# A vision tower block on one core: fp32 projections from high and low halves, or native in row pairs

## The chip, the cores and the metric

The kernel runs on one core of a Trainium2 chip. The metric is the device time of one execution in microseconds (us). Besides DMA the core has five engines: TensorE (PE: matmuls, and PEld, its weight loads), VectorE (DVE), ScalarE (ACT), GpSimd (POOL) and SyncE (SP, which here only issues DMAs). Each runs its own list of instructions in the order in which it is written; semaphores join them.

## The reference

```python
# x (4, 64, 56, 56); h becomes (4, 3137, 64), its first token the class token
h = window_attention(x)      # xt @ w1.T + b1, 8 heads of 8, 4x4 windows, shifted, + pos_emb,
                             # masks, softmax, @ V, then @ w2.T + b2
h = concatenate([cls_tok, h], axis=1)
# retention
X = layernorm(h);  Q = rope(X @ W_Q);  K = rope(X @ W_K);  V = X @ W_V
h = h + (einsum('bqd,bkd->bqk', Q, K) * D) @ V      # D[n,m] = GAMMA**(n-m) for n >= m, else 0
# mixture of 16 experts, the best two of each token
x = layernorm(h);  gate_logits = x @ gate_w + gate_b
topk_w = softmax(top 2 of gate_logits)
h_e = relu(x @ w1[e] + b1[e]);  out_e = h_e @ w2[e] + b2[e]
y = x + sum of topk_w * out_e over the two experts
h = h + layernorm(y) * gamma + beta
```

All is fp32. A token has 64 numbers, an expert 128 hidden ones.

## The kernel before

**Tiles.** An image is cut into 7 blocks of 8 rows, 448 tokens each (`BT`); 4 images make 28 blocks, and block 0 is the class token (width 112). A block is 4 chunks of 112 tokens (`CT`) where tokens lie on partitions, or 448 columns where features do. The experts are computed densely: every expert for every token, scaled by a gate that is zero for all but two.

**Order.** The work is a software pipeline written out by hand. `slot(s)` is run 35 times on every engine; each stage has a number in `PE_AT`, `ACT_AT`, `DVE_AT`, `POOL_AT`, `SP_AT`. That number modulo 128 (`STEPS`) is its place within a slot, and divided by 128 it says how many slots late its block is. So in one slot an engine works on some six blocks. The numbers set the order only; the waits are on semaphores. `free(...)` waits for whoever read the PSUM bank last. There are 5 shared banks (`BANK`), two for the up projections (`up_ps`), one in which the experts' outputs are summed (`down_ps`).

**How fp32 is multiplied.** Some products are plain fp32 matmuls: the scores (L508), the values (L544), the output projection (L557), the retention's scores and its near and far parts (L634, L672, L683), the experts' down projections (L757). Each leaves two records in the trace. The projections of 64 inputs are done otherwise: the operand is stacked as a high half (rounded to fp32r) and a low half (the rest) on 128 partitions, and multiplied by the high and the low part of the weights, in type fp32r, one record each. For that, before every such product one engine copies (rounding) and another subtracts: x by `w_split` on ACT (L816) and POOL (L1323), the normed tokens by `r_evac_xn` (L900) and `r_low_xn` (L1128), the experts' input by `r_evac_x2` (L942) and `r_low_x2` (L1207). Where the weights' parts stand beside one another (v L495, retention v L609, gates L703) the two halves of the result are added by DVE (L1085, L1148, L1218 and L1219). The parts of the weights are made at the start by DVE (`set_up_window`, `set_up_retention`, `set_up_experts`).

**Shapes on the array.** A matmul uses all 128 rows and columns of TensorE, or part: two outputs of 64 columns beside each other (values, retention state L654, down: a "couple" of experts), four of 32 (L508), or two sets of 64 rows (L634, L638, L683: chunks 0 and 1 in rows 0 to 63, chunks 2 and 3 in rows 64 to 127). I call these full, column, quarter and row shape.

**An expert.** `e_up` (L750) makes 128x448 in `up_ps[e % 2]`. For nine experts DVE takes it out with maximum, and times the gate, in one instruction (L1255); for seven ACT applies the relu (L968) and POOL multiplies by the gate (L1402). `e_down` (L757) adds a couple's products to `down_ps`, which `e_open` (L740) has opened with the bias rows. `e_total` copies it, `e_fold` (L772) turns it to tokens with a stacked identity and so adds its two halves.

Of the kernel before, what the change touches and what calls it, by code (L numbers as in the profile page):

```python
# [24 lines left out]
CT = 2 * SIDE  # L25
# [19 lines left out]
ACT_AT = dict(x=162, k=175, q=190, v=236, exp=292, probs=311, values=336, out=372, norm1=395, xn=419,  # L45
              move_k=450, kt=504, rv=425, norm2=549, x2=556, exp_gate=591, gates=640, relu=(678, 686, 692, 703,
              749, 773, 785), total=811, norm3=851)
DVE_AT = dict(v=224, rv=440, softmax=236, normalise=269, stats1=347, xn=396, rotate=400, mask=473, state=489,
              residual=507, stats2=520, x2=536, top=576, ids=588, inverse=590, gated=(654, 663, 676, 715, 722,
              734, 755, 778, 779), added=803, stats3=808)  # L50
POOL_AT = dict(x=167, shift=208, normalise=297, root1=325, rotate=429, root2=509, base=642, diff=560,
               denominator=566, gates=575, gated=(682, 683, 701, 713, 715, 728, 766), root3=815, finish=835)
SP_AT = dict(x=186, k=185, v_out=229, v=262, gates_out=612, gates=(616, 628, 659, 688), store=832)
BANK = dict(qk=2, v=4, scores=1, probs=0, values=0, out=3, xn=0, rq=0, rk=3, rv=1, state=3, ret_a=2, x2=4,
            gate=3, turned=0, fold=3, rscores_a=2, rscores_b=1, ret_b=0)
SLOTS_MORE = 6
# [12 lines left out]
    "experts": (("w_up", 128, (EXPERTS, FF)), ("b_up", FF, (EXPERTS,)), ("w_down", FF, (EXPERTS, EMB)),  # L69
# [28 lines left out]
def build_tower(nc, I, y, v_hbm, gates_hbm):  # L98
    ctx = ExitStack()
    with ctx:  # L100
# [19 lines left out]
        qk_raw = views["w_qk"]  # L120

        qk_w = [sb(f"qk_w{s}", [128, 2, EMB], F32R) for s in "hl"]
        v_raw = views["w_v"]
        v_w = sb("v_w", [128, 2, EMB], F32R)
# [6 lines left out]
        r_raw = views["w_ret"]  # L131
        r_w = [sb(f"r_w{s}", [128, 4, EMB], F32R) for s in "hl"]
        rv_w = sb("rv_w", [128, 2, EMB], F32R)
# [4 lines left out]
        gate_raw = views["w_gate"]  # L138

        gate_w = sb("gate_w", [128, 2, EXPERTS], F32R)  # L140
        gate_bias = views["b_gate"]
        expert_ids = views["expert_ids"]
        up_raw = views["w_up"]
        up_w = [sb(f"up_w{s}", [128, EXPERTS, FF], F32R) for s in "hl"]
# [8 lines left out]
        fold_w = sb("fold_w", [128, EMB])  # L153
# [6 lines left out]
        x_in = sb("x_in", [128, BT])  # L160
        x_split = sb("x_split", [128, BT], F32R)
# [23 lines left out]
        xn_split = sb("xn_split", [128, BT], F32R)  # L185
# [12 lines left out]
        gate_part = sb("gate_part", [CT, CHUNKS, EXPERTS])  # L198
# [13 lines left out]
        x2_split = [sb(f"x2_split{i}", [128, BT], F32R) for i in range(2)]  # L212
# [22 lines left out]
        x_loaded = sem("x_loaded")  # L235
        x_high = sem("x_high")
        x_ready = sem("x_ready")
# [4 lines left out]
        v_high = sem("v_high")  # L242
# [22 lines left out]
        xn_high = sem("xn_high")  # L265
        xn_split_ready = sem("xn_split_ready")
        rqk_done = sem("rqk_done")
        rv_done = sem("rv_done")
        v2_high = sem("v2_high")
# [10 lines left out]
        ret_done = sem("ret_done")  # L280
        h2_ready = sem("h2_ready")
# [3 lines left out]
        x2_high = sem("x2_high")  # L285
        x2_split_ready = sem("x2_split_ready")
        gl_done = sem("gl_done")
        chain_top = sem("chain_top")
# [20 lines left out]
        moe_folded = sem("moe_folded")  # L309
        moe_added = sem("moe_added")  # L310
# [58 lines left out]
        SETUP_WINDOW, SETUP_RETENTION, SETUP_EXPERTS, SETUP_BIAS = 8, 15, 18 + DVE_EXPERTS, 21 + DVE_EXPERTS  # L369
# [10 lines left out]
        def _(sp):  # L380
            def load_x(n):

                for half in (0, 64):
                    sp.dma_start(x_in[half:half + 64, :],
                                 I["x"][n - 1]).then_inc(x_loaded, 16)
# [7 lines left out]
            def load_next_x(n):  # L393
                if n == LAST:
                    return
                sp.wait_ge(x_ready, n)
                load_x(n + 1)

            def w_expand_k(n):
                if n >= 2:  # L400
                    sp.wait_ge(s_done, n - 1)
                else:
                    sp.wait_ge(filled, FILLED_HEADS)
                sp.wait_ge(k_copied, 2 * n)
                for h in range(HEADS):
                    sp.dma_start(k_heads[h:128:HEADS, h].rearrange("p w q -> p (w q)"),
                                 k_sb[h:128:HEADS, :]).then_inc(k_heads_in, 16)
# [65 lines left out]
        def _(pe):  # L473
# [3 lines left out]
            def w_project_qk(n):  # L477

                pe.wait_ge(x_ready, n)
                if n == 1:  # L480
                    pe.wait_ge(setup, SETUP_WINDOW)
                free(pe, n, ((h2_ready,), 3, 0, 1), ((k_dec_ready,), 3, 0, 1), ((q_ready,), 1, 1, 2))
                out = bank[BANK["qk"]]
                for s in range(2):
                    last = mm(out[:, 0:BT], qk_w[s][:].rearrange("p a b -> p (a b)"), x_split[:], start=(s == 0), stop=(s == 1))  # L485
                last.then_inc(qk_done, 1)

            def w_project_v(n):
                pe.wait_ge(x_ready, n)
                if n == 1:  # L490
                    pe.wait_ge(setup, SETUP_WINDOW)
                free(pe, n, ((x2_split_ready,), 3, 0, 1), ((v_copied,), 1, 1, 1))
                out = bank[BANK["v"]]
                for t in range(4):
                    last = mm(out[0:CT, t * 128:(t + 1) * 128], x_split[:, t * CT:(t + 1) * CT],  # L495
                              v_w[:].rearrange("p s n -> p (s n)"), start=True, stop=True)
                last.then_inc(v_done, 1)

            def w_scores(n):
# [3 lines left out]
                free(pe, n, ((k_dec_ready,), 2, 0, 1), ((v2_ready,), 2, 0, 1), ((max_ready,), 1, 1, 1))  # L503
# [8 lines left out]
            def w_turn_probs(n):  # L512
                pe.wait_ge(probs_ready, n)
                free(pe, n, ((rot_ready,), 1, 0, 1),
                     ((xn_split_ready,), 1, 0, 1),
                     ((h2_ready,), 2, 0, 1),
                     ((gates_split_ready,), 3, 0, 1),
                     ((att_t_ready,), 1, 1, 2),
# [7 lines left out]
            def w_values(n, wr):  # L526

                if wr == 0:
                    pe.wait_ge(probs_t_ready, n)
                    pe.wait_ge(v_heads_in, 16 * HEADS * n)  # L530
                    free(pe, n, ((probs_t_ready,), 0, 1, 1),
                     ((rot_ready,), 1, 0, 1),
                     ((xn_split_ready,), 1, 0, 1),
                     ((h2_ready,), 2, 0, 1),
                     ((gates_split_ready,), 3, 0, 1),
# [12 lines left out]
            def w_project_out(n):  # L548
                pe.wait_ge(att_t_ready, 2 * n)
                free(pe, n, ((top_ready,), 2, 0, 1),  # L550
                     ((moe_added,), 4, 0, 1),
                     ((rot_ready,), 1, 0, 1),
                     ((chain_state,), 2, 0, 3),
# [15 lines left out]
            def r_turn_xn(n):  # L569
                if n == 0:  # L570
                    pe.wait_ge(loaded["window"], 16)
                pe.wait_ge(xn_ready, n + 1)
                free(pe, n, ((h2_ready,), 1, 0, 1),
                     ((gates_split_ready,), 2, 0, 1),
                     ((att_t_ready,), 0, 1, 2),
                     ((probs_t_ready,), 0, 1, 1),
                     ((rot_ready,), 1, 0, 1),
                     ((xn_split_ready,), 1, 0, 1))
# [953 lines left out]
```

## Time and profile before

| | |
|---|---|
| median of 3 runs | 786.04 us |
| lowest and highest of them | 785.93 and 796.1 us |
| the profiled execution | 793.38 us |
| its span on the core | 791.6 us |
| busy PE, PEld, DVE, ACT, POOL | 747.7, 536.3, 499.1, 512.7, 596.1 us |

The span is from the first instruction to the last, the time is what the device reports around it. Busy time of PE is a union of modelled intervals: a matmul's record is longer than the time after which the next may start, so for PE the distance between starts is the better measure. The granted clock is a share of 2.4 GHz.

### The profile page before, as it was taken

To read this page: it belongs to the slowest core of one execution; us is meant where nothing else is said; L and a number is where in the kernel's file an instruction comes from. 1 tells how busy PE (TensorE), PEld (TensorE's weight loads), DVE (VectorE), ACT (ScalarE), POOL (GpSimd) and SP (SyncE) were. 2 spreads that over 40 slices of the span, in tenths; PEclk is the share of its full clock that TensorE was granted. 3 is DMA by queue.
4 is the path that set the end of the run, shared out by engine and by line. 5 is a ranking of instruction groups with operands and counts; after the bars stand their busy time and mean duration, and the time that the engine had idled before them with its cause. 6 is when DMAs were issued, how large, how long until landed. Compare 5 with 4: busy or idle time off the path is not lost.

```text
span 791.6 us, 20903 instructions
## 1 busy us (share of the span) xinstructions
PE 747.7 (94%) x6836; PEld 536.3 (68%) x6836; DVE 499.1 (63%) x1487; ACT 512.7 (65%) x1168; POOL 596.1 (75%) x973
## 2 busy tenths in 40 slices
PE   2668999999999999999999999999999999999995
PEld 1558877776777777776776767776777767766542
DVE  3255576676666676676766776676766766676542
ACT  2345577667777677666777677776777677765542
POOL 4234587888778887788878887788878887787774
PEclk9995799999999999999999999999999999999998
DMA  2514475675556645565546644665546645465550
GB/s 74 140 33 100 120 240 168 217 224 143 194 144 203 216 131 164 174 209 174 173 130 204 203 139 159 184 204 165 181 129 210 208 130 178 152 199 194 192 195 13
DMA packets 153131, 130.82 MB, mean 165 GB/s; under 512 B 126656, under 2 KB 137408, under 8 KB 152896
## 3 DMA queue, kind: packets, MB, share of 16 engines
q1 hardware_dynamic: 153024, 129.49, 52.8%
q8 instruction: 56, 0.92, 0.5%
q14 instruction: 51, 0.42, 0.2%
HBM read 118.97 MB, written 7.26 MB: 159 GB/s over the span
## 4 chain that ended last, share of the span: by engine, by line
PE 89%; POOL 3%; issue 3%; DVE 1%; SPq 1%; ACT 1%; DMA 1%; POOLq 0%; DVEq 0%; ACTq 0%
PE up L750 25%; PE down L757 23%; PE bank L544 6%; PE bank L508 4%; PE bank L557 3%; PE bank L565 3%; PE bank L672 3%; PE bank L598 3%; PE bank L772 3%; PE bank L634 2%; PE bank L683 2%; PE down L740 2%; PE bank L485 2%; PE bank L522 1%; PE bank L495 1%
## 5 line engine op out<-in xcount | busy, mean ns | idle before, releaser
L1255 DVE SCALAR_TENSOR_TENSOR hidden<-up,up_bias_neg,gate_rows 128x448 f32<-128x448 f32 (+1 forms) x261 | 174.2, 668 | 150.6 <-PE up L750 141.5
L1402 POOL TENSOR_TENSOR hidden<-hidden,gate_rows 128x448 f32<-128x448 f32 (+1 forms) x203 | 225.4, 1118 | 51.7 <-ACT hidden L968 49.8
L757 PE MATMUL down<-hidden,packed_experts 128*64 128x448 f32 (+1 forms) x928 | 201.8, 546 | 0.0
L750 PE MATMUL up<-x_split,up_wh 128*128 128x448 f32 (+1 forms) x464 | 189.4, 408 | 1.4 <-DVE hidden L1255 1.1
L968 ACT ACTIVATE hidden<-up,packed_experts 128x448 f32<-128x448 f32 (+1 forms) x203 | 126.0, 621 | 87.1 <-PE up L750 83.6
L750 PE MATMUL up<-x_split,up_wl 128*128 128x448 f32 (+1 forms) x464 | 169.9, 366 | 0.0
L750 PEld LDWEIGHTS up<-x_split,up_wh 128*128 128x128 f32 x464 | 89.2, 192 | 68.3 <-issue 58.1
L757 PEld LDWEIGHTS down<-hidden,packed_experts 128*64 128x64 f32 x928 | 54.0, 137 | 59.1 <-issue 45.8
L1356 POOL TENSOR_TENSOR rstd<-var_eps,half_power 112x4 f32<-112x4 f32 (+1 forms) x87 | 87.1, 1001 | 6.8
L750 PEld LDWEIGHTS up<-x_split,up_wl 128*128 128x128 f32 x464 | 89.5, 193 | 3.5
L887 ACT ACTIVATE x<-h,shift,rstd 112x128 f32<-112x128 f32 x113 | 46.7, 483 | 18.1 <-POOL shift L1357 18.1
L544 PEld LDWEIGHTS bank<-probs_t,v_heads 128*64 128x64 f32 x1568 | 50.8, 144 | 9.3 <-issue 7.7
L1354 POOL TENSOR_TENSOR moments<-stats,moment_scale 112x8 f32<-112x8 f32 (+1 forms) x87 | 17.9, 205 | 51.9 <-DVE stats L1116 51.8
L544 PE MATMUL bank<-probs_t,v_heads 128*64 128x16 f32 x1568 | 53.5, 214 | 1.2 <-ACT probs_t L864 0.8
L887 ACT ACTIVATE xn<-h,shift,rstd 112x128 f32<-112x128 f32 x113 | 46.7, 483 | 6.3 <-POOL shift L1357 4.1
L1329 POOL TENSOR_TENSOR shifted<-logits,row_max 128x512 f32<-128x512 f32 x28 | 30.8, 1099 | 18.7 <-DVE row_max L1097 18.7
L887 ACT ACTIVATE normed<-res,shift,rstd 112x64 f32<-112x64 f32 x113 | 40.6, 429 | 5.4 <-POOL shift L1357 4.7
L508 PE MATMUL bank<-k_heads,q_zero 128*32 128x128 f32 x896 | 33.5, 295 | 10.3 <-DMA k_heads<-k_sb 6.6
L900 ACT ACTIVATE xn_split<-bank 128x448 fp32r<-128x448 f32 (+1 forms) x29 | 15.5, 535 | 41.9 <-PE bank L565 41.9
L1116 DVE BATCH_NORM_STATS2 stats<-h 112x6 f32<-112x128 f32 x114 | 28.2, 288 | 22.0 <-ACT h L880 21.0
L974 ACT ACTIVATE total<-down 128x448 f32<-128x448 f32 (+1 forms) x29 | 15.5, 535 | 34.2 <-PE down L757 34.2
L1175 DVE SCALAR_TENSOR_TENSOR state<-state,bank 64x64 f32<-64x64 f32 x108 | 23.7, 219 | 19.0 <-PE bank L654 16.1
(150 smaller groups left out, 1526.9 us busy)
## 6 DMA issues: line engine op xcount, KB each, us to landing
gate_rows<-gates_hbm SPq DMA_DIRECT2D x112, 896.0 KB, 6.1
x_in<-in_x SPq DMA_DIRECT2D x56, 112.0 KB, 2.7
k_heads<-k_sb SPq DMA_DIRECT2D x224, 14.0 KB, 2.3
v_heads<-v_hbm SPq DMA_DIRECT2D x224, 14.0 KB, 4.4
v_hbm<-v_tok SPq DMA_DIRECT2D x28, 112.0 KB, 2.4
rotary<-in_rotary SPq DMA_DIRECT2D x7, 448.0 KB, 4.0
out_y<-h SPq DMA_DIRECT2D x28, 112.0 KB, 2.0
packed_experts<-in_experts SPq DMA_DIRECT2D x1, 1640.0 KB, 8.4
```

The lines of the kernel that those rows point to most:

```text
L508: last = mm(out[32 * c:32 * c + 32, g * 128:(g + 1) * 128], q_zero[:, p].rearrange("p w q -> p (w q)"), k_heads[:, :, p], start=True, stop ...
L544: last = mm(out, v_heads[:, k, 2 * odd + wr].rearrange("p h d -> p (h d)"), probs_t[:, col:col + QUERIES], start=True, stop=True)
L557: last = mm(out[0:CT, c * EMB:(c + 1) * EMB], att_t[:, c * CT:(c + 1) * CT], out_w[:], start=True, stop=True)
L750: last = mm(up_ps[e % 2][:, 0:width(n)], up_w[s][:, e], x2_split[n % 2][:, 0:width(n)], start=(s == 0), stop=(s == 1))
L757: last = mm(down_ps[64 * half:64 * half + 64, 0:width(n)], down_w[:, e], hidden[:, (EXPERTS * n + e) % HIDDEN_BUFS, 0:width(n)], start=Fal ...
L887: last = A(out[:, c], broadcast(src[:, c], 1, 2) if twice else src[:, c], ACT.Identity, bias=shift[k][:, c:c + 1], scale=rstd[k][:, c:c + 1])
L968: A(hidden[:, (EXPERTS * n + e) % HIDDEN_BUFS, 0:width(n)], up_ps[e % 2][:, 0:width(n)], ACT.Relu, bias=up_bias[:, e:e + 1]).then_inc(relu ...
L1116: ins = dve.bn_stats(stats[k][:, 2 * i:2 * i + 2].rearrange("p c s -> p (c s)"), pair)
L1255: dve.scalar_tensor_tensor(hidden[:, (EXPERTS * n + e) % HIDDEN_BUFS, 0:w], up_ps[e % 2][:, 0:w], up_bias_neg[:, e:e + 1], gate_rows[:, e, ...
L1329: TT(shifted[:], logits[:], broadcast(row_max[:], 3, QUERIES), ALU.subtract).then_inc(shifted_ready, 1)
L1356: ch(TT(rstd[k][:, 0:C], var_eps[k][:, 0:C], half_power[:, 0:C], ALU.pow))
L1402: TT(middle, middle, gate_rows[:, e, 0:w], ALU.mult).then_inc(gated_pool, 1)
```

## The change

1. The high and low parts are gone. q and k of a block (64 inputs, in rows 0 to 63) and v (rows 64 to 127), the retention's q and k, its v, the gates, and the up projections are native fp32 matmuls of 64 rows, two of them in the two row halves of the array and in two PSUM banks. The experts' up weights lie with the even expert in rows 0 to 63 and the odd one in rows 64 to 127, so `e_up` does a couple, after both banks are free. The splitting and adding instructions on ACT, DVE and POOL fall away, and so do the DVE casts of the weights.
2. The near part of the retention is cut by keys, 0 to 63 and 64 to 111, into two banks; the residual then takes two additions in a chain.
3. `e_fold` transposes 128 columns of each chunk instead of multiplying by a stacked identity; DVE then adds the two halves (two chained additions).
4. At the start: half of block 1's `k_heads` copies are issued by ACT, the bias matmul covers 9 experts instead of 16 and comes after the gate projection, x is double buffered, and loaded a block ahead.
5. All orders (`*_AT`), the banks and their `free` lists are new. Nine experts stay on DVE, and the output projection stays one matmul of 65 rows per chunk.

```diff
-PE_AT = dict(qk=192, v=227, scores=266, probs=348, values=(364, 365), out=379, xn=407, rqk=428, rv=431,
-             rscores=502, state=520, near=523, far=531, x2=567, gate=608, turned=644, open=714, up=(671, 686,
-             696, 701, 717, 720, 741, 743, 753, 757, 769, 770, 780, 786, 789, 792), down=(750, 751, 773, 788,
-             797, 798, 819, 820), fold=835)
+PE_AT = dict(qkv=15, scores=112, probs=159, values=(186, 188), out=193, xn=245, rqk=255, rv=254, rscores=319,
+             state=344, near=360, far=365, x2=394, gate=400, turned=482, open=560, up=(524, 538, 561, 573, 583,
+             613, 627, 637), down=(576, 588, 606, 628, 630, 649, 660, 664), fold=678)
...
+DVE_AT = dict(softmax=107, normalise=146, stats1=219, rotate=272, mask=323, state=349, residual=357, stats2=359,
+              top=415, ids=428, inverse=432, gated=(538, 545, 555, 559, 596, 609, 618, 637, 641), added=675,
+              stats3=680)
...
+                mm(bank[BANK["qk"]][:, 0:BT], qk_w[0:64].rearrange("p a b -> p (a b)"), x_in[n % 2][0:64, :],
+                   start=True, stop=True).then_inc(qk_done, 1)
                 for t in range(4):
-                    last = mm(out[0:CT, t * 128:(t + 1) * 128], x_split[:, t * CT:(t + 1) * CT],
-                              v_w[:].rearrange("p s n -> p (s n)"), start=True, stop=True)
+                    last = mm(bank[BANK["v"]][0:CT, t * EMB:(t + 1) * EMB], x_in[n % 2][64:128, t * CT:(t + 1) * CT],
+                              v_w[64:128, :], start=True, stop=True)
...
                 for k, out in ((0, bank[BANK["rq"]]), (1, bank[BANK["rk"]])):
-                    for s in range(2):
-                        last = mm(out[:, 0:width(n)], r_w[s][:, 2 * k:2 * k + 2].rearrange("p a b -> p (a b)"),
-                                  xn_split[:, 0:width(n)], start=(s == 0), stop=(s == 1))
+                    rows = slice(64 * k, 64 * k + 64)
+                    last = mm(out[:, 0:width(n)], r_w[rows, 2 * k:2 * k + 2].rearrange("p a b -> p (a b)"),
+                              xn_t[rows, 0:width(n)], start=True, stop=True)
...
                 for c in range(chunks(n)):
-                    last = mm(bank[BANK["ret_b" if c // 2 else "ret_a"]][0:CT, (c % 2) * EMB:(c % 2 + 1) * EMB],
-                              att[:, c], v2[:, c], start=(c % 2 == 0), stop=(n == 0))
+                    for side, rows in (("a", slice(0, 64)), ("b", slice(64, CT))):
+                        last = mm(bank[BANK["ret_" + side]][0:CT, c * EMB:(c + 1) * EMB], att[rows, c], v2[rows, c],
+                                  start=(c == 0), stop=(n == 0))
...
-                for e in range(EXPERTS):
+                for e in GATED:
...
-            def e_up(n, e):
-                if e == 0:
-                    pe.wait_ge(x2_split_ready, n + 1)
-                if e >= 2:
-                    pe.wait_ge(*taken(n, e - 2))
-                elif n:
-                    pe.wait_ge(*taken(n - 1, e - 2 + EXPERTS))
-                for s in range(2):
-                    last = mm(up_ps[e % 2][:, 0:width(n)], up_w[s][:, e], x2_split[n % 2][:, 0:width(n)], start=(s == 0), stop=(s == 1))
-                last.then_inc(up_done, 1)
+            def e_up(n, j):
+
+
+                if j == 0:
+                    pe.wait_ge(x2_t_ready, n + 1)
+                for half in range(2):
+                    if j:
+                        pe.wait_ge(*taken(n, 2 * j - 2 + half))
+                    elif n:
+                        pe.wait_ge(*taken(n - 1, EXPERTS - 2 + half))
+                for half in range(2):
+                    rows = slice(64 * half, 64 * half + 64)
+                    mm(up_ps[half][:, 0:width(n)], up_w[rows, j], x2_t[n % 2][rows, 0:width(n)],
+                       start=True, stop=True).then_inc(up_done, 1)
...
-                    last = mm(out[0:CT, c * EMB:(c + 1) * EMB], total[:, c * CT:(c + 1) * CT], fold_w[:], start=True, stop=True)
+                    last = pe.transpose(out[0:CT, c * 128:(c + 1) * 128], total[:, c * CT:(c + 1) * CT], ident[:])
...
-            def w_split(n):
-                pool.wait_ge(x_high, n)
-                TT(x_split[0:64, :], x_in[0:64, :], x_split[0:64, :].bitcast(F32), ALU.subtract).then_inc(x_ready, 1)
...
-            def r_low_x2(n):
-                if n == 0:
-                    e_bias()
-                dve.wait_ge(x2_high, n + 1)
-                TT(x2_split[n % 2][64:128, 0:width(n)], bank[BANK["x2"]][64:128, 0:width(n)],
-                   x2_split[n % 2][64:128, 0:width(n)].bitcast(F32), ALU.subtract).then_inc(x2_split_ready, 1)
```

## Rows read from the trace of the kernel before

**Rows 1.** Windows: length, busy (records) of PE, PEld, DVE, ACT, POOL, clock, DMA

```profile
0.00:60.00 60.00, 30.20 (x298) 25.57 (x298) 23.84 (x72) 20.65 (x49) 22.18 (x50) 0.99 0.31 82
240.00:360.00 120.00, 120.00 (x1123) 85.28 (x1122) 81.20 (x243) 85.56 (x195) 98.06 (x158) 1.00 0.59 179
```

**Rows 2.** Timeline of PE, two folds ten blocks apart: start, length, line, tiles, records

```profile
401.12 0.91 PE L772 MATMUL bank<-fold_w,total 128*112 128x64 f32 x8
...
654.12 0.91 PE L772 MATMUL bank<-fold_w,total 128*112 128x64 f32 x8
```

**Rows 3.** Timeline of PE, the stretch behind the first fold, all in full shape

```profile
401.84 0.45 PE L740 MATMUL down<-gates_split,b_wh 128*128 128x448 f32 x1
...
402.33 0.36 PE L750 MATMUL up<-x_split,up_wh 128*128 128x448 f32 x1
...
403.15 0.60 PE L522 MATMUL bank<-packed_window,probs_n 128*128 128x128 f32 x4
403.50 0.56 PE L703 MATMUL bank<-gate_w,x_split 128*112 128x32 f32 x4
403.91 0.59 PE L495 MATMUL bank<-v_w,x_split 128*112 128x128 f32 x4
404.33 0.42 PE L750 MATMUL up<-x_split,up_wh 128*128 128x448 f32 x1
```

**Rows 4.** Timeline of PE, down couples in column shape between up projections in full shape

```profile
416.95 0.97 PE L757 MATMUL down<-hidden,packed_experts 128*64 128x448 f32 x4
417.85 0.47 PE L750 MATMUL up<-x_split,up_wh 128*128 128x448 f32 x1
418.16 0.36 PE L750 MATMUL up<-x_split,up_wl 128*128 128x448 f32 x1
418.36 0.55 PE L565 MATMUL bank<-packed_window,xn 112*128 112x112 f32 x4
...
419.26 1.72 PE L757 MATMUL down<-hidden,packed_experts 128*64 128x448 f32 x8
420.92 0.47 PE L750 MATMUL up<-x_split,up_wh 128*128 128x448 f32 x1
```

**Rows 5.** Timeline of PE, from full shape to the retention's scores in row shape

```profile
409.30 0.37 PE L750 MATMUL up<-x_split,up_wl 128*128 128x448 f32 x1
409.60 0.35 PE L634 MATMUL bank<-qk_rot,crossed 64*112 64x112 f32 x1
409.60 0.35 PE L634 MATMUL bank<-crossed,qk_rot 64*112 64x112 f32 x1
409.78 0.26 PE L634 MATMUL bank<-qk_rot,crossed 64*112 64x112 f32 x1
...
409.88 0.26 PE L634 MATMUL bank<-qk_rot,crossed 64*112 64x112 f32 x1
```

**Rows 6.** Timeline of PE, the near part

```profile
414.61 1.00 PE L672 MATMUL bank<-v,att 112*112 112x64 f32 x8
415.42 0.45 PE L750 MATMUL up<-x_split,up_wh 128*128 128x448 f32 x1
```

**Rows 7.** Groups by line and form: busy, mean ns | idle before, and what ended it

```profile
L1255 DVE SCALAR_TENSOR_TENSOR hidden<-up,up_bias_neg,gate_rows 128x448 f32<-128x448 f32 x252 | 171.2, 680 | 145.5 <-PE up L750 136.4 <-DMA gate_rows<-gates_hbm 5.0
```

**Rows 8.** The same view for POOL, one line

```profile
L1323 POOL TENSOR_TENSOR x_split<-x_in,x_split 64x448 fp32r<-64x448 f32 x28 | 31.9, 1140 | 0.4 <-ACT x_split L816 0.4
```

**Rows 9.** The chain that ended last, in its first 110 us: start, length, what

```profile
10.02 0.56 SPq L406
...
39.15 1.13 DVE up_wh L1061
...
41.91 2.30 DVE up_wl L1026
...
47.79 3.55 PE down L728 x32
```

**Rows 10.** The clock granted to TensorE in 40 slices of the span, in tenths

```profile
PEclk9995799999999999999999999999999999999998
```

More of the change, by code:

```diff
@@ L48 @@
[L48 to L53, printed above, removed]
@@ new lines @@
+POOL_AT = dict(shift=70, normalise=77, root1=171, rotate=211, root2=314, base=455, diff=349, denominator=399,
+               gates=418, gated=(482, 516, 532, 559, 564, 579, 586), root3=653, finish=680)
+SP_AT = dict(x=16, k=42, v_out=37, v=48, gates_out=444, gates=(529, 539, 550, 541), store=689)
+BANK = dict(qk=1, v=0, scores=1, probs=3, values=4, out=4, xn=3, rq=2, rk=4, rv_a=0, state=2, ret_a=0, x2=3,
+            gate_a=2, turned=3, fold=0, rscores_a=0, rscores_b=2, ret_b=4, rv_b=1, gate_b=4)
@@ L59 @@
+SLOTS_MORE = 5
 RELU = (1, 3, 5, 7, 9, 11, 13)
@@ L607, in r_project_v @@
-                out = bank[BANK["rv"]]
-                for c in range(chunks(n)):
-                    last = mm(out[0:CT, c * 128:(c + 1) * 128], xn_split[:, c * CT:(c + 1) * CT],
-                              rv_w[:].rearrange("p s n -> p (s n)"), start=True, stop=True)
+                pe.wait_ge(xn_t_ready, n + 1)
+                free(pe, n, ((h2_ready,), 1, 0, 1),
+                     ((k_dec_ready,), 1, 0, 1),
+                     ((moe_added,), 4, 0, 1),
+                     ((v_copied,), -1, 1, 1),
+                     ((v2_ready,), 1, 0, 1))
@@ L611, in r_project_v @@
+                free(pe, n, ((max_ready,), -1, 1, 1), ((q_ready,), -1, 1, 2), ((v2_ready,), 1, 0, 1))
+                for c in order(n):
+                    rows = slice(64 * (c // 2), 64 * (c // 2) + 64)
+                    last = mm(bank[BANK["rv_" + "ab"[c // 2]]][0:CT, (c % 2) * EMB:(c % 2 + 1) * EMB],
+                              xn_t[rows, c * CT:(c + 1) * CT], r_w[rows, 4], start=True, stop=True)
                 last.then_inc(rv_done, 1)
@@ L797, in slot @@
                     for n in at(PE_AT["open"]): e_open(n)
-                    for k in range(EXPERTS):
-                        for n in at(PE_AT["up"][k]): e_up(n, k)
+                    for j in range(COUPLES):
+                        for n in at(PE_AT["up"][j]): e_up(n, j)
                     for j in range(COUPLES):
@@ L927, in r_evac_v @@
                     act.wait_ge(ret_done, n)
-                A(v2[:, 0:chunks(n)],
-                  bank[BANK["rv"]][0:CT, 0:chunks(n) * 128].rearrange("p (c s n) -> p c s n", s=2, n=EMB)[:, :, 0],
-                  ACT.Copy).then_inc(v2_high, 1)
+                for half in range((chunks(n) + 1) // 2):
+                    m = min(2, chunks(n))
+                    last = A(v2[:, 2 * half:2 * half + m],
+                             bank[BANK["rv_" + "ab"[half]]][0:CT, 0:m * EMB].rearrange("p (c n) -> p c n", n=EMB), ACT.Copy)
+                last.then_inc(v2_ready, 1)
             def r_norm2(n):
```

322 lines of the change are left out of this document (133 added, 189 removed).

## The prediction

> **What bounds the kernel.** First the windows view: in a stretch of 120 us in the middle PE is busy for all 120, POOL for 98, ACT and DVE for 86 and 81 [rows 1]. Then the timeline of PE: ten blocks lie between the folds at 401.12 and 654.12 [rows 2], so a block takes 25.30 us. So TensorE sets the pace, and nothing that only frees ACT, DVE or POOL can shorten the steady part. What counts is the sum of PE's own distances from start to start, and then the two ends of the span. The granted clock is at its full level (2.4 GHz) nearly throughout, but below it on average in slices 4 and 5 of 40, from 59 to 99 us [rows 10].
>
> **What PE's work costs now.** In full shape two experts' up projections, four fp32r records of 448 columns, take 403.15 - 402.33 = 0.82 us; four transposes 0.35, the gates 0.41, v 0.42 [rows 3]; the fold 0.72 (401.12 to 401.84) [rows 2, 3]. A down couple is native fp32, two outputs at a time. One couple between full-shape work takes 0.90 us, two in a row 1.66 [rows 4], so a couple within a run costs 0.76 and 0.14 goes to changing shape. That 0.14 has two parts. Leaving: the last up record before another shape holds PE for 0.30 instead of 0.205 (409.30 to 409.60) [rows 5], so 0.09. Entering: 0.05 with 64 columns of weights is what is left. Entering with 128 columns costs more: the first up record behind a couple takes 0.31 (417.85 to 418.16) instead of 0.205 [rows 4], so 0.10. Entering the row shape with 112 columns costs 0.18 against the 0.10 of the records that follow, 0.08 more [rows 5]. A change into a shape whose first weights are 128 wide is thus 0.19, another 0.14.
>
> **The change on PE, part by part.** (a) Up projections. No row shows a row pair of 448 columns. The nearest are the down couple (448 columns, native, two column halves: 0.76) and the retention's scores, where both row halves start together and their passes follow each 0.10 us for 112 columns [rows 5]. Scaled by width that is at most 0.40 a pass, 0.80 a couple. I take 0.76. Then 8 couples save 8 x (0.82 - 0.76) = 0.48 us a block. It is small because the old way was two cheap records per expert and the new one is two dear ones that share the array; halving the rows gives back only what native fp32 costs. Bounds: 0.80 (saves 0.16), and 1.14 if the four records go in three steps (loses 2.6). (b) The retention's q and k are one such couple: -0.06. (c) q and k with v: q and k alone take 2 x 0.38 = 0.76 in the upper rows, v's 8 records of 112 weight columns at 0.10 take 0.80 in the lower ones. Side by side 0.80 against 0.40 + 0.42 now, one after the other 1.56. I take side by side and allow 0.05 for what fits badly: +0.03. (d) Retention v and gates: 8 native records in row pairs are 4 steps of 0.10, as now: 0. (e) Near part: now 0.81 for 8 records [rows 6]; 16 records in pairs are 8 steps of 0.10: 0. Bounds for (d) and (e): the steps could be as short as a 64-column row pass, about half, which gains 0.4; if pairs did not overlap, they lose 0.8. (f) The fold: four transposes instead of 8 records, 0.72 - 0.35 = 0.37 saved. Sum of (a) to (f): -0.88 us a block.
>
> (g) Against it stands the new order. I read both `PE_AT` lists modulo 128 and noted each stage's shape. Before, one slot has 14 changes of shape: the up projections, the retention's q, k and v, all projections and transposes are full, and run in long stretches. After, the up projections are in row shape while transposes, the output projection and the opening stay full and down and values are column shape. The order becomes column, full (x2), row (up, qkv, gate), column, row, full (probs, fold, open), row, column, row, column, full (out), row, column (down, state, down), full, row (up, near, far), quarter, row, column, full, column, row: 21 changes. Eight of the 21 enter the row shape with 128 weight columns, before three entered the full shape with an up projection behind a couple. So 8 x 0.19 + 13 x 0.14 = 3.34 against 3 x 0.19 + 11 x 0.14 = 2.11: +1.23 us. With -0.88 that is +0.35; I take off 0.10, since even within the full shape the first up record behind other work takes 0.05 more than 0.205 (404.33 follows v, and 402.33 follows the opening after 0.49 us for two records [rows 3]), and most such neighbours go. Result +0.25 us a block, 28 x 0.25 = +7 us.
>
> The rule in the Trainium skill, "TensorEngine Tiling (Array Packing)", Key Properties, is that changing the tiling mode, not just the tile, drains TensorE. This trace agrees: 0.09 us of leaving at each change [rows 4, 5]. The page gives no price.
>
> **Does the new order keep PE fed?** Off PE the change removes POOL's 1.14 per block [rows 8], ACT's copy of x and DVE's two subtractions and two additions, and gives DVE two chained additions more. The three do 17 to 21 us of work per 25.3 now (81, 86 and 98 of 120 [rows 1]), and less afterwards. All this is hidden by PE now, so I cost it at nothing. I walked along PE's new order with the prices above and set each producer beside it. The tightest: the third up couple starts some 0.5 us after DVE (0.68 [rows 7]) and ACT have emptied the two banks; it must wait for both, where before each expert waited for one. The first couple has 1.0, the others 1 or more; POOL's gates come 2 to 5 us before their down couples. The gate rows' DMAs have some 11 us of PE's work from the turned gates to their first use; in the trace of before they hold DVE up for 5.0 us in all [rows 7]. SP now waits for the last experts of the block before (third gate load) ahead of `v_out` and the second-last gate load and the copies of k and v behind it; those are used 9 us later at the earliest. So no stall is costed; if the cover went, each 0.5 us would be 14 us in all.
>
> **The ends.** At the start PE is busy for 30.2 of 60 us [rows 1]. In the chain there are eight copies of k issued one by one at 0.6 us, DVE's casts of the up weights (1.13 and 2.30), and the bias matmuls, 3.55 for 32 records [rows 9]. After: four issues on SP (2.5 us saved), no casts (3.4), 18 records (1.6), no subtraction for the first x (1.1 [rows 8]): 8.6 us. Other chains lie close behind (values wait not for the copies of v alone, but for a softmax that passes four engines), and at half clock the first native q, k takes 2 x 0.76 = 1.5 us instead of 0.8. I take 6 of the 8.6; bounds 1 and 9. At the end, the last block's gates are turned only some 7 us of PE's work before its first up couple (six couples of up and down), where a steady slot has ten; its gate loads may then be late. I allow +1 for that, between 0 and 3; no row here prices it.
>
> Sum: +7 - 6 + 1 = +2 on the profiled execution's span of 791.6, and the same on the median: 788. The profiled execution (793.38) is 7 us above the median of the runs shown; I keep only the difference.
>
> **The rivals.**
> A. Faster: leaving and entering the row shape is nearly free between native matmuls, because loads into the other row half overlap. For: the two row halves' loads start together. Against: the trace's one entry into a row pair from full shape costs 0.18 in sum [rows 5]. If the 8 row entries cost 0.05 instead of 0.19, and the steps of near, v and gates shorten by 0.4, a block takes 25.55 - 1.1 - 0.4 = 24.0: 788 - 42 = 746; with half of it 767. It decides (2%) once a block is under 24.8.
> B. Slower: the changes of shape are dearer than what I read. For: 21 of them, and a couple must now have both its loads of 128 columns; against: the down couples' 0.14 repeats in every block. With 0.27 for each of the 8 row entries and q, k and v half in sequence (+0.35), a block takes 26.5, and the time is 788 + 28 x 1.0 = 816. It is over 2% from 26.1 us a block on, that is +0.07 on each entry.
> C. Matmuls of a pair keep strict order: even expert's first and second record, then the odd one's. Each couple takes 3 x 0.38 = 1.14: 9 couples x 0.38 = +3.4 a block, 788 + 96 = 884. Against: couples of down records and row pairs of scores start two at once [rows 5]. The Trainium skill, "TensorE: Matmul & The Clock Gate", Part 3, does say that matmuls are strict first-in first-out in start and end; these rows do not show it, and the forecast does not rest on it.
> D. The new order stalls somewhere, for instance at the up couples that wait for two banks: 0.5 us a block gives 802, 1 us 816.
>
> **Chances.** Forecast 0.50, A 0.22, B 0.15, C 0.03, D 0.10. Two per cent, about what a measurement of this kernel can tell from no change, are 770.3 and 801.8 us. Part of A stays within 2% (0.04) and D lies on both sides of its line: faster 0.20, same 0.52, slower 0.28. The range leaves out the far half of A, the far parts of B and D, and C: 765 to 812.
>
> **What would show it.** Fold to fold 25.5 us, and PE busy near 100% in the middle. Up couples two records at once, starts 0.38 apart, 0.76 within a row stretch and 0.95 alone; the fold 0.35; q, k and v 0.8 together; near 0.8. POOL, DVE and ACT under 20 us a block. PE's idle time in the first 60 us near 24 instead of 29.8. I am wrong if idle time of PE with a releaser on DVE, ACT or POOL shows in the middle (D), if up couples take over 1.0 us (B, C), or if entries are below 0.1 (A).

## The result, and the profile after

| | before | after |
|---|---|---|
| median of 20 runs each, us | 787.26 | 785.25 |
| lowest and highest | 784.85, 796.1 | 782.04, 786.06 |
| span of the profiled execution | 791.6 | 782.2 |
| from fold to fold, steady | 25.30 | 25.36 |
| first fold (block 0) at | 98.1 | 87.4 |
| fold of block 22 to the end | 137.5 | 137.2 |

The ratio is 0.9947, with a 95% interval from 0.9924 to 0.997: 0.5% faster, where I had forecast 0.25% slower. The steady part did not get faster: it costs 0.06 us more a block. What was won was won before the first fold, where the two profiled executions differ by 10.7 us; how much of that is the change is taken up below.

Timeline of PE after the change, two folds ten blocks apart, as [rows 2]: (644.96 - 391.36) / 10 = 25.36 us.

```profile
391.36 0.60 PE L774 MATMUL bank<-packed_window,total 128*112 128x128 f32 x4
...
644.96 0.60 PE L774 MATMUL bank<-packed_window,total 128*112 128x128 f32 x4
```

The windows view, with the columns of [rows 1]. PE still works without a break in the middle. DVE has 75 us of work in 120 instead of 81, POOL 94 instead of 98, ACT 83 instead of 86, and none of it shows in the pace. In the first 60 us PE is busy for 41.3 instead of 30.2, a small part of it because records last longer at half clock, which covers the last 15 us of the 60 here and covered 1.4 before.

```profile
0.00:60.00 60.00, 41.32 (x393) 33.11 (x395) 19.84 (x62) 24.69 (x61) 21.47 (x55) 0.88 0.42 99
240.00:360.00 120.00, 120.00 (x1234) 67.26 (x1232) 74.60 (x229) 83.46 (x197) 93.88 (x156) 1.00 0.57 170
```

The same timeline within one block, against [rows 3 to 6]. The distance from one start to the next is the price.

```profile
389.92 1.02 PE L752 MATMUL up<-x_t,packed_experts 64*128 64x448 f32 x4
390.87 0.66 PE L503 MATMUL bank<-packed_window,probs_n 128*128 128x128 f32 x4
391.36 0.60 PE L774 MATMUL bank<-packed_window,total 128*112 128x128 f32 x4
391.72 0.45 PE L738 MATMUL down<-gates_split,b_wh 128*128 128x448 f32 x1
...
394.99 1.02 PE L752 MATMUL up<-x_t,packed_experts 64*128 64x448 f32 x4
395.84 0.26 PE L622 MATMUL bank<-qk_rot,crossed 64*112 64x112 f32 x1
395.94 0.26 PE L622 MATMUL bank<-qk_rot,crossed 64*112 64x112 f32 x1
...
402.48 0.91 PE L665 MATMUL bank<-v,att 64*112 64x64 f32 x16
403.23 0.26 PE L676 MATMUL bank<-state_cls,qk_rot 64*112 64x64 f32 x1
...
408.88 0.52 PE L590 MATMUL bank<-packed_retention,xn_t 64*112 64x64 f32 x8
409.23 0.97 PE L576 MATMUL bank<-xn_t,packed_retention 64*128 64x448 f32 x4
...
412.43 0.54 PE L475 MATMUL bank<-x_in,packed_window 64*128 64x448 f32 x1
412.43 0.61 PE L478 MATMUL bank<-packed_window,x_in 64*112 64x64 f32 x5
...
413.18 0.51 PE L701 MATMUL bank<-packed_retention,x_t 64*112 64x16 f32 x8
413.62 1.72 PE L759 MATMUL down<-hidden,packed_experts 128*64 128x448 f32 x8
```

An up couple followed by another shape takes 390.87 - 389.92 = 0.95 us, one followed by work in row shape 0.85 (394.99 to 395.84). The fold takes 0.36. The projection of q and k and that of v start together and take 0.75 in all (412.43 to 413.18), the gates 0.44 (413.18 to 413.62). The near part takes 0.75 (402.48 to 403.23), the retention's v 0.35 (408.88 to 409.23). The retention's scores behind an up couple pay nothing to enter: their second passes follow after 0.10 (395.84 to 395.94), where in [rows 5] it was 0.18.

At the start, the timeline of PE shows where the time came from. Before:

```profile
7.86 0.74 PE L485 MATMUL bank<-x_split,qk_wh 128*128 128x448 f32 x1 [7.86 <-POOL x_split L1323]
...
16.28 1.94 PE L508 MATMUL bank<-k_heads,q_zero 128*32 128x128 f32 x32 [6.64 <-DMA k_heads<-k_sb]
...
35.61 1.94 PE L508 MATMUL bank<-k_heads,q_zero 128*32 128x128 f32 x32 [2.67 <-issue]
...
45.29 0.71 PE L598 MATMUL bank<-xn_split,r_wh 128*128 128x448 f32 x1 [5.01 <-DVE xn_split L1128]
```

After; the bracket is the idle time ahead and its releaser, as above:

```profile
5.96 1.11 PE L475 MATMUL bank<-x_in,packed_window 64*128 64x448 f32 x1 [5.96 <-DMA x_in<-in_x]
...
13.41 1.93 PE L491 MATMUL bank<-k_heads,q_zero 128*32 128x128 f32 x32 [5.59 <-DMA k_heads<-k_sb]
...
30.21 1.93 PE L491 MATMUL bank<-k_heads,q_zero 128*32 128x128 f32 x32 [0.30 <-ACT q_zero L844]
...
35.06 1.01 PE L590 MATMUL bank<-packed_retention,xn_t 64*112 64x64 f32 x8 [0.63 <-ACT xn_t L900]
```

The first projection starts 1.9 us earlier, the first scores 2.9, the second block's scores 5.4, and the retention's projection of block 1, which had waited behind DVE's casts of the up weights [rows 9], 10.2.

### The profile page after: what moved, and what is told of

Read it like the earlier page. It is cut to its first block, busy times and chain, and to the rows that moved or that the text cites. A ratio compares the mean times of both kernels' runs of the same rounds, so it can differ in the third digit from the quotient of the medians.

```text
span 782.2 us, 21824 instructions
## 1 busy us (share of the span) xinstructions
PE 747.9 (96%) x7273; PEld 426.4 (55%) x7273; DVE 449.9 (58%) x1388; ACT 498.3 (64%) x1168; POOL 563.5 (72%) x945
## 4 chain that ended last, share of the span: by engine, by line
PE 94%; DVE 2%; issue 1%; POOL 1%; ACT 1%; DMA 1%; ACTq 0%; SPq 0%; POOLq 0%; DVEq 0%
PE up L752 27%; PE down L759 25%; PE bank L524 7%; PE bank L545 4%; PE bank L491 4%; PE bank L537 4%; PE bank L576 3%; PE bank L665 3%; PE bank L478 2%; PE bank L503 2%; PE bank L715 2%; PE bank L774 2%; PE bank L622 2%; PE bank L676 2%; PE bank L590 1%; PE bank L701 1%
## 5 line engine op out<-in xcount | busy, mean ns | idle before, releaser
L1350 POOL TENSOR_TENSOR hidden<-hidden,gate_rows 128x448 f32<-128x448 f32 (+1 forms) x203 | 224.7, 1114 | 34.3 <-ACT hidden L970 34.1
L752 PE MATMUL up<-x_t,packed_experts 64*128 64x448 f32 (+1 forms) x928 | 234.9, 583 | 4.8 <-DVE hidden L1210 4.8
L759 PE MATMUL down<-hidden,packed_experts 128*64 128x448 f32 (+1 forms) x928 | 212.8, 550 | 1.2 <-POOL hidden L1350 1.2
L970 ACT ACTIVATE hidden<-up,packed_experts 128x448 f32<-128x448 f32 (+1 forms) x203 | 126.6, 623 | 87.4 <-PE up L752 85.6
L752 PEld LDWEIGHTS up<-x_t,packed_experts 64*128 64x128 f32 x928 | 71.5, 188 | 75.7 <-issue 56.5
L759 PEld LDWEIGHTS down<-hidden,packed_experts 128*64 128x64 f32 x928 | 49.4, 136 | 81.2 <-issue 56.1
L1283 POOL TENSOR_TENSOR probs_n<-probs,row_inv 128x512 f32<-128x512 f32 x28 | 29.6, 1057 | 47.3 <-DVE row_inv L1075 47.3
L871 ACT ACTIVATE att_t<-bank,packed_window 64x224 f32<-64x224 f32 x56 | 24.8, 444 | 34.1 <-PE bank L524 33.4
L944 ACT ACTIVATE x_t<-bank 128x448 f32<-128x448 f32 (+1 forms) x29 | 15.5, 534 | 35.3 <-PE bank L545 35.3
L537 PEld LDWEIGHTS bank<-packed_window,att_t 65*112 65x112 f32 x224 | 26.2, 190 | 18.6 <-issue 17.9
L475 PE MATMUL bank<-x_in,packed_window 64*128 64x448 f32 x56 | 29.2, 604 | 6.0 <-DMA x_in<-in_x 6.0
L665 PEld LDWEIGHTS bank<-v,att 64*112 64x112 f32 x452 | 28.4, 185 | 10.4 <-issue 10.4
```

The source lines that it names most:

```text
L537: last = mm(out[0:CT, c * EMB:(c + 1) * EMB], att_t[:, c * CT:(c + 1) * CT], out_w[:], start=True, stop=True)
L665: last = mm(bank[BANK["ret_" + side]][0:CT, c * EMB:(c + 1) * EMB], att[rows, c], v2[rows, c], start=(c == 0), stop=(n == 0))
L752: mm(up_ps[half][:, 0:width(n)], up_w[rows, j], x2_t[n % 2][rows, 0:width(n)], start=True, stop=True).then_inc(up_done, 1)
L759: last = mm(down_ps[64 * half:64 * half + 64, 0:width(n)], down_w[:, e], hidden[:, (EXPERTS * n + e) % HIDDEN_BUFS, 0:width(n)], start=Fal ...
L970: A(hidden[:, (EXPERTS * n + e) % HIDDEN_BUFS, 0:width(n)], up_ps[e % 2][:, 0:width(n)], ACT.Relu, bias=up_bias[:, e:e + 1]).then_inc(relu ...
L1350: TT(middle, middle, gate_rows[:, e, 0:w], ALU.mult).then_inc(gated_pool, 1)
```

## The experiments

Two questions were open. First, is the steady pace really the sum of TensorE's own starts, with a price for each change of shape, or does something else fill the time? Second, the profiled spans differ by 9.4 us and the medians by 2: what did the start bring?

**Three moves in PE's order, and one of them alone.** Nothing but stage numbers changes in `PE_AT`. The three moves are shown; the one alone is `xn=248`.

```diff
-PE_AT = dict(qkv=15, scores=112, ... out=193, xn=245, ... turned=482, ...
+PE_AT = dict(qkv=15, scores=116, ... out=200, xn=248, ... turned=457, ...
```

> The changed kernel with three moves in PE's order alone: the scores behind the seventh up couple, the output projection and the turned gates side by side between the fifth up couple and the second down couple, and the transposes of xn behind the fifth down couple. Same instructions, 18 changes of shape a block instead of 21. Theory 1 (TensorE's starts add up, a change of shape costs 0.09 for leaving and some 0.05 for entering): 25.36 - 3 x 0.14 = 24.94 us from fold to fold, 12 us less in all, ratio to the kernel before 0.980. Theory 2 (the shape changes cost little and the pace is set by waits that happen to fill the time): 25.36 or more, since each move gives away slack; ratio 0.995 or above.

> The changed kernel with one move: the transposes of xn behind the fifth down couple instead of before it, so column, full, column, row becomes column, full, row: 20 changes of shape a block. Theory 1: 25.36 - 0.14 = 25.22 us a block, 4 us less in all, ratio to the kernel before 0.990. Theory 2: no change, 0.995.

Measured: 0.9839 of the kernel before (0.9792 to 0.9886) for the three, 0.9898 (0.9849 to 0.9947) for one. Fold to fold with three moves, (635.52 - 386.06) / 10 = 24.95 us:

```profile
386.06 0.60 PE L774 MATMUL bank<-packed_window,total 128*112 128x128 f32 x4
...
635.52 0.60 PE L774 MATMUL bank<-packed_window,total 128*112 128x128 f32 x4
```

and with the one move, 25.22:

```profile
390.13 0.60 PE L774 MATMUL bank<-packed_window,total 128*112 128x128 f32 x4
...
642.29 0.60 PE L774 MATMUL bank<-packed_window,total 128*112 128x128 f32 x4
```

Theory 1 had said 24.94 and 25.22. Each change of shape taken out gave 0.14 us a block, with the same instructions. Theory 2 falls. The three moves make a kernel that beats both: 776.5 us, where the kernel before took 792.1 in the same round. The whole execution gained less than 28 x 0.41 = 11.5 us: its span is 8.4 us shorter than that of the change (773.8 against 782.2), and from the fold of block 22 to the end it takes 138.3 us instead of 137.2.

**The near part whole again.** DVE's residual goes back to two independent additions with it (not shown).

```diff
-                    for side, rows in (("a", slice(0, 64)), ("b", slice(64, CT))):
-                        last = mm(bank[BANK["ret_" + side]][0:CT, c * EMB:(c + 1) * EMB], att[rows, c], v2[rows, c],
-                                  start=(c == 0), stop=(n == 0))
+                    last = mm(bank[BANK["ret_b" if c // 2 else "ret_a"]][0:CT, (c % 2) * EMB:(c % 2 + 1) * EMB],
+                              att[:, c], v2[:, c], start=(c % 2 == 0), stop=(n == 0))
...
```

> The changed kernel with part 2 undone: the near part is again one matmul of 112 rows per chunk, in full shape, in the place where it is cut by keys now, between an up couple and the far part, both in row shape. DVE's residual is two independent additions again. Theory 1: the records cost 0.81 instead of 0.74, and two changes of shape come in, 0.14 each: 25.36 + 0.35 = 25.7 us a block, +10 us, ratio to the kernel before 1.007. Theory 2: the cut itself neither gains nor loses, 0.995.

Measured: 1.0042 (1.0007 to 1.0077), and from fold to fold (653.18 - 396.32) / 10 = 25.69 us:

```profile
396.32 0.60 PE L773 MATMUL bank<-packed_window,total 128*112 128x128 f32 x4
...
653.18 0.60 PE L773 MATMUL bank<-packed_window,total 128*112 128x128 f32 x4
```

Without the cut a block takes 0.33 us more, where theory 1 had said 0.35: twice the number of matmuls is worth it because the shape does not change.

**The fold as a multiplication again.**

```diff
-                    last = pe.transpose(out[0:CT, c * 128:(c + 1) * 128], total[:, c * CT:(c + 1) * CT], ident[:])
+                    last = mm(out[0:CT, c * EMB:(c + 1) * EMB], total[:, c * CT:(c + 1) * CT], fold_w[:], start=True, stop=True)
...
```

> The changed kernel with part 3 undone: the fold multiplies by the stacked identity again (8 records instead of 4), DVE adds once. No change of shape. Theory 1: 0.72 instead of 0.36 us, 25.72 us a block, +10 us, ratio to the kernel before 1.008. Theory 2: DVE's shorter chain after the fold makes up for it, 0.995 to 1.000.

Measured: 1.0067 (1.0032 to 1.0102); (654.84 - 397.57) / 10 = 25.73 us:

```profile
397.57 0.91 PE L775 MATMUL bank<-fold_w,total 128*112 128x64 f32 x8
...
654.84 0.91 PE L775 MATMUL bank<-fold_w,total 128*112 128x64 f32 x8
```

The full 0.36 us shows in every block. DVE's shorter chain gives nothing back.

**The kernel before without POOL's low part of x.** This kernel leaves the low part of x out, so its q, k and v are not exact; it is there for its time only.

```diff
-                A(x_split[:], x_in[:], ACT.Copy).then_inc(x_high, 1)
+                A(x_split[:], x_in[:], ACT.Copy).then_inc(x_ready, 1)
...
-            def w_split(n):
-                pool.wait_ge(x_high, n)
-                TT(x_split[0:64, :], x_in[0:64, :], x_split[0:64, :].bitcast(F32), ALU.subtract).then_inc(x_ready, 1)
```

> The kernel before without the low half of x: POOL's subtraction (1.14 us a block) is left out and ACT's copy releases the projection at once, so x enters rounded to fp32r and its low part is missing from q, k and v. Theory 1 (TensorE's own sum sets the pace): 25.30 us a block as before, and at most 1 to 2 us from the start; ratio 0.998. Rival (what the change takes off POOL, ACT and DVE is what brings the gain): POOL's 1.14 us show, up to 0.3 us a block, ratio below 0.99.

Measured: 1.0007 (0.9955 to 1.006), and (654.08 - 401.08) / 10 = 25.30 us, as before. In the windows view POOL's work in the 120 us in the middle falls from 98.1 to 92.6:

```profile
240.00:360.00 120.00, 120.00 (x1124) 85.28 (x1121) 81.19 (x243) 85.50 (x195) 92.61 (x153) 1.00 0.59 178
```

The first fold comes at 97.2 us instead of 98.1. So POOL's share of what dropping the halves saves is worth nothing to the steady pace, and 0.9 us at the start. The same for DVE and ACT is argued from PE being busy throughout, and was not tried by itself.

**Two of the start edits, undone in the one kernel and made in the other.** The copies of k and the experts in the bias, as they are made in the kernel before:

```diff
-                for h in range(HEADS):
+                for h in range(HEADS if n > 1 else HEADS // 2):
...
-                for e in range(EXPERTS):
+                for e in GATED:
...
```

> The changed kernel with two of its start edits undone: all eight copies of k of block 1 issued on SP, and the bias matmul over 16 experts (32 records). If the start is one chain (theory 1): +2.0 for the four issues and +1.5 for 14 records at the low clock, so the first fold comes at 90.9 us instead of 87.4, 25.36 us a block as before, +3.5 us in all, ratio to the kernel before 0.999. If another chain lies just behind (theory 2): the first fold at 88 to 89.

> The kernel before with only these two start edits made: four of block 1's copies of k issued by ACT, the bias matmul over the nine experts that need it. Theory 1: the first fold 3.5 us earlier than 98.1, 25.30 us a block unchanged, ratio 0.996. Theory 2: DVE's casts of the up weights, 3.4 us on the chain of before, and the values that wait for v's copies take the place: 1 us, ratio 0.999.

Measured without them in the kernel after: first fold at 90.2 us instead of 87.4, span 785.3 instead of 782.2, ratio 0.9942 (0.9909 to 0.9975). The kernel before with them: first fold at 95.4 instead of 98.1, span 788.8, ratio 0.9947 (0.9901 to 0.9994). That is 2.8 and 2.7 us of the 3.5 that theory 1 gave, in the profiled executions. The second pair is the cleaner one: the clock was at half for 30.7 us before the first fold with and without the edits, while without them in the kernel after it was at half for 20 us instead of 34. The two ratios overlap with those of the kernels that they come from, so the times alone show neither. The rest of the start's gain is put down to the other places that the two timelines above show (no casts, x a block ahead, no subtraction for the first x). Of these only the subtraction was tried by itself, in the kernel without POOL's low part, and moved the first fold by 0.9 us.

**Matmuls to keep the clock up.** In each kernel, native matmuls of a constant tile were put into TensorE's idle time at the start.

```diff
+            def fill(k):
+                for _ in range(k):
+                    mm(down_ps[:, 0:BT], idle_w[:, 0:128], idle_w[:, 0:BT], start=True, stop=True)
...
+                            fill(2)
+                        w_project(n)
+                        if n == 1:
+                            fill(3)
...
```

> The version with the three moves, and matmuls of a constant tile in TensorE's idle time at the start: two native ones of 448 columns before the first projection, three behind it (their result is not used). If the half clock between 45 and 79 us of that version hangs on TensorE's idle time in the first 15 us, the clock is full earlier and stays there, and up to 17 us of time at half clock are won: 760 us, ratio 0.966. If it does not hang on it: the same as without them, ratio 0.984, or up to 1 us more where a dummy matmul delays the first scores.

Measured: 775.9 us, ratio 0.9793 (0.9733 to 0.9854) where the version without them had 0.9839 (0.9792 to 0.9886): the intervals overlap, the profiled spans differ by 1.8 us, and the first fold comes at 84.6 us instead of 87.0. The granted clock was at half from 14.3 to 41.6 us, from 45 to 59 and from 79 to 86, together 48 us, where without the filling it was at half once, from 45 to 79. So the matmuls moved the half clock and did not remove it. The hoped-for 17 us did not come. The view's clock is also no measure of the first 40 us: without the filling it reads full there, and yet the 32 records of a block's scores take 1.93 us (at 30.35), as at half clock, against 1.08 later. The filling made the records short from 7.4 to 14.3 us, and from there to 41.6 they were as long as without it. It stays open what makes the clock fall. TensorE had been busy for 3.7 of the 6.8 us before it fell at 14.3, and for 9.2 of the 10 us before it fell at 45 in the version without.

**The kernel before, profiled again.**

> The kernel before, profiled once more, since its times lie between 784 and 796 us and the first profiled execution took 793. If the half clock behind the fill (59 to 89 us in that execution) is what varies, an execution near 786 shows less of it, with the first fold and 25.30 us a block otherwise alike; one near 793 shows the same 31 us.

> The kernel before, a third profiled execution, for the same question as the second: time, granted clock from 45 to 100 us, first fold, and the distance from fold to fold of 25.30 us.

> The kernel before with matmuls of a constant tile in TensorE's idle time at the start (three native ones of 448 columns before the first projection, four behind v's; results not used). If where the half clock falls decides between the levels, the pattern of the granted clock moves and with it the first fold and the time, within 784 to 796; 25.30 us a block unchanged. If the start's chain alone sets it, the first fold stays at 98 us.

Measured: 788.66, 792.6 and 792.89 us. First the two plain ones, from 60 to 98 us, in the windows view (the clock is the third number from the end); PE's first 60 us are alike in both, 29.4 and 29.2 us busy.

```profile
60.00:98.00 38.00, 34.33 (x397) 30.45 (x398) 25.90 (x90) 26.61 (x67) 24.01 (x47) 0.82 0.53 135
```

```profile
60.00:98.00 38.00, 35.93 (x311) 32.24 (x312) 20.67 (x64) 21.48 (x53) 19.77 (x38) 0.64 0.45 114
```

In the first the clock is at half for 13.7 us of this stretch, 397 matmul records are done, the first fold is at 92.6 us and the span 786.8. In the second it is at half for 27.3 us, 311 records, first fold 97.3, span 790.8. The execution profiled at first had 30.7 us of half clock, 98.1 and 791.6. The block takes 25.30 us in all of them. So the two levels of the kernel before, 784 to 789 and mostly 791 to 796, fit how long the half clock lasts while TensorE is already the bound. The other 48 executions of this kernel, timed beside the experiments, agree: the 21 with a mean granted clock of 0.987 or more took 784.4 to 787.7 us, the 27 with less took 789.4 to 795.9. With the filling matmuls the half clock covered 34 us from 16 us on and another 30.7 from 64 us on, and the first fold stayed at 97.7.

## Why the prediction was right or wrong

**What bounds it: right.** TensorE's sum of starts. Putting 0.36 us of records back, or taking a change of shape out, showed in full; taking out POOL's work did not show.

**(a), up projections: right.** 0.85 and 0.95 against 0.76 plus 0.09 for leaving and 0.10 for entering. Rival C (strict order in a pair) would have been 1.14 and more.

**(c), q, k and v side by side: right in kind,** 0.75 against the 0.80 plus 0.05 for a bad fit that I took, and 1.56 in sequence. One record of q and k and those of v start at once although all of q and k's are written first.

**(f), the fold: right,** 0.36.

**(g) and the step that failed: "I take off 0.10", and with it "+0.25 us a block, 28 x 0.25 = +7 us".** Measured +0.06, so 28 x 0.06 = +1.7. The mechanism (cheaper records, dearer order) holds, and so does the price of a change: 0.14, by experiment. The error is in what was set against it. Here is every distance of one block (401.12 to 426.42 before, 391.36 to 416.72 after), in groups, beside what the prediction's own prices give for it:

| part of a block, us | before | after | forecast change | measured |
|---|---|---|---|---|
| up projections | 7.58 | 7.24 | -0.08 | -0.34 |
| transposes of xn, of the experts' input and of the probabilities | 1.03 | 1.55 | +0.28 | +0.52 |
| q, k, v and gates | 1.23 | 1.19 | +0.12 | -0.04 |
| down couples | 6.66 | 6.93 | +0.28 | +0.27 |
| all else, no stage off by more than 0.05 | 8.80 | 8.45 | -0.35 | -0.35 |
| sum | 25.30 | 25.36 | +0.25 | +0.06 |

The -0.08 for the up projections is -0.48 for the records, +0.50 for five more entries at 0.10, and the -0.10. That last term stood for the first up record behind other work, within the full shape. The trace of before has five such places, two of them at 404.33 [rows 3] and 415.42 [rows 6]:

```profile
404.59 0.37 PE L750 MATMUL up<-x_split,up_wl 128*128 128x448 f32 x1
...
411.10 0.45 PE L750 MATMUL up<-x_split,up_wh 128*128 128x448 f32 x1
411.38 0.36 PE L750 MATMUL up<-x_split,up_wl 128*128 128x448 f32 x1
...
415.71 0.36 PE L750 MATMUL up<-x_split,up_wl 128*128 128x448 f32 x1
...
418.67 0.45 PE L750 MATMUL up<-x_split,up_wh 128*128 128x448 f32 x1
418.96 0.37 PE L750 MATMUL up<-x_split,up_wl 128*128 128x448 f32 x1
...
425.12 0.45 PE L750 MATMUL up<-x_split,up_wh 128*128 128x448 f32 x1
425.41 0.36 PE L750 MATMUL up<-x_split,up_wl 128*128 128x448 f32 x1
```

They hold PE for 0.26, 0.28, 0.29, 0.29 and 0.29 us instead of 0.205 each, 0.39 in all (0.36 by the table), and all five are gone after the change. The old order paid nearly as much at these places as at an entry into another shape, and I counted 0.10 of it.

Two more prices were off. Three of the four transposing stages cost 0.07 to 0.09 more than my prices, behind another shape where they had not stood or ahead of one: the transposes of xn take 0.53 after against 0.31 before (418.36 to 418.67), those of the experts' input 0.53 against 0.37, those of the probabilities 0.49 against 0.35. No run isolates why.

```profile
406.59 0.60 PE L545 MATMUL bank<-packed_window,xn 112*128 112x112 f32 x4
407.12 0.97 PE L759 MATMUL down<-hidden,packed_experts 128*64 128x448 f32 x4
...
411.04 0.60 PE L545 MATMUL bank<-packed_window,x 112*128 112x112 f32 x4
411.57 1.02 PE L752 MATMUL up<-x_t,packed_experts 64*128 64x448 f32 x4
```

And q, k, v and the gates came 0.10 and 0.06 cheaper. The near part and the retention's v, 0.75 and 0.35, came as priced: 0.81 less the 0.05 of an entry that goes, and 0.45 less the 0.09 of a leaving that goes. So the block is 0.19 below the forecast by -0.26, +0.24 and -0.16, and it is luck that the first two nearly cancel. (One reading was loose too: the down couple at 416.95 stands behind the far part in row shape, not between full-shape work [rows 4]; its 0.90 is the same.)

With +0.06 put in for +0.25, my own sum would have been 1.7 - 6 + 1 = -3.3 us, and the sign right; with the one failed term alone set to 0.36, it would have been -5.3. A sum of two terms of 7 and 6 us with opposite signs, each uncertain by 2 or more, had no sign to give; I should have said so.

**The new order feeds PE: right.** PE is busy for all of the 120 us, and even the version that takes away 0.41 us a block keeps it so. Rival D did not occur. Nor did rival A: entries into the row shape cost 0.10 for 128 columns, as read, and near and the retention's v did not come below their price. Nor rival B. PE's idle time in the first 60 us is 18.7 us, where I had said near 24; the longer records at half clock are part of that.

**The ends.** The start brought 10.7 us between the profiled executions, 87.4 against 98.1, but the one of before was of its upper level. Against its second execution (92.6), which is of its lower level, it is 5.2, and -5.2 + 1.7 = -3.5 us, where the ratio says 0.0053 x 787 = 4.2. Turned round, the ratio over 20 runs each leaves 4.2 + 1.7 = 5.9 us for the two ends. Both fit my 6, and two start edits were shown to bring 2.7 of it; the rest is read from the timelines. At the end I had allowed +1 for late gate rows; from the fold of block 22 to the last instruction it is 137.2 against 137.5, so nothing was lost there.

## What to carry to other kernels

When one engine is busy all the time, price a change by the distances between its starts, and count every change of array shape as an instruction of its own: here 0.14 us, against 0.36 for the whole fold. Do the same for the old kernel with the same care: here five first loads within one shape, 0.36 us a block, were taken at 0.10, and that alone turned the forecast's sign. Dropping the high and low halves turned two cheap passes into two dear ones that share the array, and the gain on the neighbour engines was hidden; ordering its instructions so that shapes stay together then brought more (1.1% on top) than the whole rewrite (0.5%). When two terms of a sum nearly cancel, forecast "no change, sign unknown", and look at several executions before a start-up is read from one.

## What the runs showed of the hardware that I had not expected

- A row pair of native fp32 matmuls need not be alike: one of 448 columns in the upper rows and eight records of 64 columns in the lower ones ran side by side in 0.75 us, though the trace's two passes of the first alone take that long.
- In the first 100 us the granted clock fell to half (1.2 GHz), in the kernels without filling matmuls for 7 to 34 us in one or two stretches between 45 and 91 us, and then stayed at full level almost to the end. TensorE had been busy for 8.9 of the 10.6 us before it fell in the kernel before and for 9.4 of 10.1 in the kernel after; in the kernel with one move it had been idle for 1.8 us.
- The granted clock in the view reads full from 0 us on, but the records do not run at full speed there. In the kernel after, the 32 records of a block's scores take 1.93 us at 13.41 and at 30.21 and 1.08 at 403.72. The records change to their full speed near 42 us in the kernel after and near 52 us in the kernel before. This accounts for a pair that looks odd by the view alone: the kernel with one move has 6.8 us of half clock and the one with three moves 34.1, and the first folds come at 87.2 and 87.0 us all the same. In the first the records stay long until 61 us, in the second until 42: the 56 records of the values take 3.17 us from 44.03 in the one and 1.81 from 43.32 in the other. The 20 executions of the kernel after fit this: their mean granted clocks lie between 0.974 and 0.993, the quickest is at 0.986 and the slowest at 0.992. Only one of them was profiled.
